# A decoder layer: the stage that makes the cross-attention queries is taken apart and its work put into the self-attention batches

## The chip, the cores and the metric

The kernel runs on one core of one Trainium2 chip. TensorE multiplies matrices into PSUM, VectorE (DVE), ScalarE (ACT) and GpSimd (POOL) do the rest, and SyncE (SP) issues every DMA. The metric is the device time of one execution in microseconds (us); the lower, the better.

## The reference

Eight batches of 256 tokens of 128 numbers pass one decoder layer: causal self-attention with 16 heads of 8 numbers, cross-attention to 1601 context rows per batch, and a mixture of eight experts. What matters here is the second:

```
x = x + attn(_layernorm(x), WQ_w, WQ_b, ...)                       # self-attention
Q = _split_heads(_layernorm(x) @ wq + bq)                          # the cross queries
K = _split_heads(ctx @ wk + bk);  V = _split_heads(ctx @ wv + bv)
attn = softmax(Q K^T / sqrt(8) + log(weights + 1e-20))
x = x + (attn @ V) @ wo + bo
x = x + ffn(_layernorm(x))
```

The cross queries of a batch need x after the self-attention of that batch, and nothing of other batches.

## The kernel before

The program is a row of stages (`nc.Block()`), and at the end of each all five engines, SyncE included, meet at a barrier: self projection, self-attention, **query stage**, cross-attention, experts. Within a stage each engine runs its own list in the order in which it is written, and waits on semaphores.

Queries and keys are used as products of bf16 parts: a float32 value is split into three bf16 parts, and six products of parts (`NPROD`) are stacked along the rows of one matmul. For this the parts go out to scratch memory in HBM (`scr_qs`, `scr_ks`) and are loaded back stacked: each part is stored once for every product that uses it, so six stores a batch.

*Self-attention* (`self_attention_stage`, L590) runs eight batches, each of eight units (u = 0 to 7). A unit has a block of scores (L732, L736), their exponential on ScalarE (L796), and values (L705). Between these stand small jobs that share a ring of three PSUM banks (`self_ring`, L561): in units 0 and 1 the context's keys for cross-attention (L138) and the last group's sums (L500), in 2 and 3 the output, in units 2 to 4 the **row scores of the next batch** (L681, L686), whose maxima VectorE takes (L854), GpSimd splits (L815 to L822) and SyncE puts into the operands (L638, "maxima rows"), and in units 5 to 7 the context's values (L146, added up by VectorE in L164) and sums. Beside it GpSimd makes the context keys' rest (L186) and third part (L191). x of batch b-1 is ready in unit 3 of batch b (L545), and its layer norm statistics are taken in unit 6 (L295).

SyncE's list for batch b: the self operands of batch b+1 (L257, L260 twice), its values (L631), context b+1 (L105), the six stores of the context keys b-1 (L120) and one of values (L123), the maxima rows (L638).

*The query stage* (`query_stage`, L913) takes all 2048 tokens at once: the rest of the statistics, the root, sixteen normalisations (L317), transposes (L337), the projection (L949), scaling and the three parts, over VectorE and ScalarE. SyncE meanwhile loads the first batch's cross keys of all four groups (`load_cross_keys`, L269, L272) and stores the first 512 tokens' parts (L251). GpSimd adds the output bias to x (L970).

*Cross-attention* first loads queries and values of the first batch (L1102, L1106), and TensorE starts with the row scores of group 0 (L1150) once all seven loads of that group have landed:

```
NL = 7
pe.wait_ge(load_in[0], 16 * NL)
```

## Time and profile before

| | us |
|---|---|
| median of 3 runs | 1007.37 (1005.86 to 1008.13) |
| the profiled execution | 1006.71 |
| its span on the core | 1004.9 |
| self-attention, begins about | 57.6 |
| query stage, begins about | 254 |
| cross-attention, begins about | 271 |
| expert stage, begins about | 839 |

The span is the part of the execution that the profile shows from its first to its last instruction; all times inside it are counted from its start. The rows in a section below name the source line (L681 is line 681 of the kernel before), the engine and the tensors written and read. Tensors named `e_w...` in self-attention are its operand stacks, which lie in memory lent by the expert weights.

### The profile page before, as it was taken

What the parts mean: (1) busy time and instruction counts of PE and PEld (TensorE: products, weight loads), DVE (VectorE), ACT (ScalarE), POOL (GpSimd) and SP (SyncE); (2) the same over time, 40 slices, a digit from 0 to 9 for tenths busy, and PEclk for the clock granted to TensorE, in tenths of its full rate; (3) what the DMA queues carried; (4) which work ended last, traced back from release to release, by engine and by line L of the source; (5) the groups of instructions that cost most, each with busy time, mean ns of one, the idle gap of its engine ahead of it and who ended that gap; (6) DMA issues with size and microseconds to landing.
All of it is one profiled execution on the core that took longest, in us unless ns stands there. A gap on an engine that the chain in (4) does not pass through costs nothing. (4 is left out here: it accounts for less than half of the span.)

```text
span 1004.9 us, 25449 instructions
## 1 busy us (share of the span) xinstructions
PE 916.1 (91%) x8712; PEld 453.3 (45%) x8720; DVE 801.1 (80%) x1738; ACT 595.6 (59%) x697; POOL 160.6 (16%) x231
## 2 busy tenths in 40 slices
PE   1749999999389999999999999999999997999998
PEld 1425555555212333333333333333333325888887
DVE  7955777775589999999999999999999923755554
ACT  2414445445305777888878878788788795422221
POOL 8546223334100000000000000000000003200000
PEclk9978999999759999999999999999999996999999
DMA  5370777777752324242424232423232100000000
GB/s 164 125 204 24 244 240 250 239 247 231 198 175 99 78 42 81 42 81 40 79 40 79 43 76 44 75 45 74 46 73 59 23 2 2 1 11 1 10 10 11
DMA packets 55050, 90.68 MB, mean 90 GB/s; under 512 B 8289, under 2 KB 39265, under 8 KB 54617
## 3 DMA queue, kind: packets, MB, share of 16 engines
q1 hardware_dynamic: 55000, 90.04, 34.1%
q8 instruction: 30, 0.49, 0.2%
q14 instruction: 20, 0.16, 0.1%
HBM read 50.46 MB, written 37.98 MB: 88 GB/s over the span
## 5 line engine op out<-in xcount | busy, mean ns | idle before, releaser
L1274 ACT ACTIVATE x_probs<-S 128x1024 f32<-128x1024 f32 (+1 forms) x416 | 424.0, 1026 | 132.2 <-PE S L1201 120.5
L1311 DVE TENSOR_REDUCE x_pmax<-ring 128x1 f32<-128x512 f32 x768 | 476.1, 680 | 21.4 <-PE ring L1150 20.9
L1177 PE MATMUL U<-x_probs,x_v 128*9 128x256 f32 (+1 forms) x3328 | 258.4, 382 | 2.0 <-ACT x_u L1265 0.4
L1150 PE MATMUL ring<-x_k,x_q 51*128 51x512 bf16 x768 | 205.2, 394 | 19.7 <-DMA x_v<-scr_v 10.8
L1201 PE MATMUL S<-x_q,x_k 54*128 54x256 bf16 (+1 forms) x1664 | 164.9, 276 | 0.6 <-ACT x_probs L1274 0.4
L1201 PEld LDWEIGHTS S<-x_q,x_k 54*128 54x128 bf16 (+1 forms) x1664 | 48.9, 96 | 161.3 <-issue 117.8
L1150 PEld LDWEIGHTS ring<-x_k,x_q 51*128 51x128 bf16 x768 | 64.2, 94 | 88.2 <-DVE x_pmax L1311 54.9
L796 ACT ACTIVATE s_probs<-S 128x1024 f32<-128x1024 f32 x64 | 51.6, 811 | 80.2 <-PE S L736 79.0
L1533 ACT ACTIVATE e_silu<-S 128x512 f32<-128x512 f32 x64 | 38.3, 598 | 100.7 <-PE S L1468 100.7
L1177 PEld LDWEIGHTS U<-x_probs,x_v 128*9 128x9 f32 (+1 forms) x3328 | 49.9, 88 | 100.9 <-issue 72.6
L1288 POOL TENSOR_TENSOR x_mparts<-x_nmax,x_zero 128x8 bf16<-128x8 f32 x32 | 6.4, 201 | 510.5 <-DVE x_nmax L1321 510.5
L854 DVE TENSOR_REDUCE s_nmax<-ring 128x2 f32<-128x512 f32 (+1 forms) x96 | 59.7, 682 | 15.4 <-PE ring L686 11.5
L1581 DVE TENSOR_TENSOR e_hid<-S,e_silu 128x512 f32<-128x512 f32 x64 | 44.0, 691 | 25.5 <-PE S L1468 22.1
L1490 PEld LDWEIGHTS ring<-e_wd,e_hid 128*128 128x128 f32 x512 | 61.9, 191 | 2.4
L1490 PE MATMUL ring<-e_wd,e_hid 128*128 128x128 f32 x512 | 62.1, 275 | 0.0
L1468 PE MATMUL S<-e_x_part,e_wg_part 128*128 (+1 forms) x192 | 58.1, 411 | 1.2 <-DVE e_hid L1581 1.2
L1627 DVE SCALAR_TENSOR_TENSOR e_res<-ring,e_r_cw,e_res 128x128 f32 (+1 forms) x112 | 31.5, 344 | 31.9 <-PE ring L1490 31.9
L1468 PE MATMUL S<-e_x_part,e_wu_part 128*128 (+1 forms) x192 | 54.6, 393 | 0.0
L1468 PEld LDWEIGHTS S<-e_x_part,e_wu_part 128*128 128x128 f32 x192 | 36.5, 190 | 8.0
L186 POOL TENSOR_TENSOR c_rest<-c_keys,c_k 128x1601 f32<-128x1601 f32 x8 | 25.8, 3225 | 88.0 <-ACT c_k L176 88.0
L164 DVE TENSOR_TENSOR c_v<-ring,c_bv 128x128 f32<-128x128 f32 (+1 forms) x128 | 25.0, 256 | 17.5 <-PE ring L146 17.4
L1468 PEld LDWEIGHTS S<-e_x_part,e_wg_part 128*128 128x128 f32 x192 | 34.5, 193 | 7.2 <-DVE e_hid L1581 1.9
(175 smaller groups left out, 930.1 us busy)
## 6 DMA issues: line engine op xcount, KB each, us to landing
scr_ks<-c_k SPq DMA_DIRECT2D x48, 400.2 KB, 6.5
x_k<-scr_ks SPq DMA_DIRECT2D x64, 300.2 KB
scr_v<-c_v SPq DMA_DIRECT2D x8, 936.0 KB, 7.9
x_v<-scr_v SPq DMA_DIRECT2D x32, 234.0 KB
c_ctx<-in_ctxT SPq DMA_DIRECT2D x8, 800.5 KB, 7.0
e_wd<-scr_ks_self SPq DMA_DIRECT2D x8, 384.0 KB, 4.2
x_q<-scr_qs SPq DMA_DIRECT2D x64, 48.0 KB
scr_qs_self<-x_k SPq DMA_DIRECT2D x10, 256.0 KB, 3.7
```

Source lines behind the costliest of these rows:

```text
L796: act.activation(probs[:, u % 4, :, 0:w], S[:, u % 2, :, 0:w], ACT.Exp)\
L854: dve.tensor_reduce(out, ring[r][:].rearrange("p (n k) -> p n k", n=cnt), AX.X, ALU.max, negate=True).then_inc(drained, 1)
L1150: pe.matmul(ring[r][:], qb[g][rows, j, qt * P:(qt + 1) * P], kb[g][rows, j, RW * c:RW * (c + 1)], start=True, stop=True)\
L1177: mm = pe.matmul(U[32 * t:32 * t + VW, 0:T], vv[g][0:m, kt, t, :], probs[0:m, (g * KT + kt) % 4, par, j * T:(j + 1) * T], start=(kt == 0), ...
L1201: mm = pe.matmul(S[0:m, u % 2, par, j * T:(j + 1) * T], kb[g][rows, j, kt * P:kt * P + m], qb[g][rows, j, :], start=True, stop=True)
L1274: act.activation(probs[0:m, u % 4, :, :], S[0:m, u % 2, :, :], ACT.Exp)\
L1311: dve.tensor_reduce(pmax[i][:, par, TT * j + qt, c:c + 1], ring[r][:], AX.X, ALU.max).then_inc(drained, 1)
L1468: mm = pe.matmul(out, stationary(i), moving(j), start=(n == 0), stop=(n == len(PAIRS) - 1))
L1490: mm = pe.matmul(yb[e % 2][:, t * D:(t + 1) * D], hid[(FT * e + f) % 4][:, t * P:(t + 1) * P], wd[:, e, f, :], start=(f == 0), stop=(f == ...
L1533: act.activation(act_out[k % 2][:], gate[k % 2], ACT.Silu).then_inc(silued, 1)
L1581: dve.tensor_tensor(hid[k % 4][:], upb[k % 2], act_out[k % 2][:], ALU.mult)\
L1627: dve.scalar_tensor_tensor(out=res[:, one, :].rearrange("p t d -> p (t d)"), in0=yb[e % 2][:, t * D:(t + 1) * D], scalar=r["cw"][:, one, e ...
```

## The change

The query stage is gone. In its place a class `Queries` holds small tiles, and each self batch b does part of the work of two earlier ones: for batch b-1 the statistics (unit 5, VectorE), the root (GpSimd, as a power of -0.5, in place of ScalarE's square root), the normalisation (unit 6, VectorE), the transposes (unit 7, TensorE, into the free half of the bank of sums), and the bias on x (GpSimd); for batch b-2 the projection (unit 1, TensorE, again in the bank of sums), scaling (VectorE), the three parts (four operations of 128x256 on GpSimd), and the six stores (SyncE). Batches 6 and 7 are finished behind the last batch.

The cross keys of the first batch, and now its queries too, are loaded in the last self batch: groups 0 and 1 ahead of the context stores of batch 6, groups 2 and 3 behind them. Cross-attention waits for six loads of a group in place of seven, and for the values on a semaphore of their own where they are used. The query weights are loaded at the start of self-attention. The first two batches and the last two are written out, and four run in a loop; before, the first and last were written out and six ran in the loop.

```diff
+def load_cross_queries(sp, scr, stacks, b, g):
+    toks = slice(b * T, (b + 1) * T) if isinstance(b, int) else bass.ds(b * T, T)
+    for par in range(2):
+        sp.dma_start(stacks.qb[g][HALF * par:HALF * par + PROWS, :, :],
+                     scr["qs"][DK * par:DK * (par + 1), :, 2 * g:2 * g + 2, toks]
+                     .rearrange("d r n t -> (d r) n t")).then_inc(stacks.loaded[g], 16)
...
+    def store(self, sp, scr, stored, c):
+        toks = slice(c * T, (c + 1) * T) if isinstance(c, int) else bass.ds(c * T, T)
+        sp.wait_ge(self.split, c * 4 + 4)
+        for r in range(NPROD):
+            sp.dma_start(scr["qs"][:, r, :, toks], self.part[Q_PART[r] - 1]).then_inc(stored, 16)
...
+    def vector_stats(self, dve, x, c):
+        dve.sem_inc(self.seen_out, 1)
+        for n in range(TT):
+            dve.bn_stats(self.st[:, n, :], self.tile(x, c, n)).then_inc(self.counted, 1)
+        dve.wait_ge(self.counted, c * TT + TT)
+        dve.sem_inc(self.seen_stats, 1)
+        for n in range(TT):
+            dve.bn_aggr(self.mv[:, n, :], self.st[:, n, :]).then_inc(self.stats, 1)
+    def vector_norm(self, dve, x, c):
+        dve.wait_ge(self.rooted, c + 1)
+        for n in range(TT):
+            dve.tensor_scalar(self.xn[:, n, :], self.tile(x, c, n), self.mv[:, n, 0:1], self.rs[:, n:n + 1],
+                              ALU.subtract, ALU.mult).then_inc(self.ready, 1)
...
+    def tensor_turn(self, pe, bank, c, ident):
+        pe.wait_ge(self.ready, c * TT + TT)
+        for n in range(TT):
+            mm = pe.transpose(bank[:, T + n * P:T + (n + 1) * P], self.xn[:, n, :], ident[:])
+        return mm
+    def tensor_project(self, pe, drained, turned, bank):
+        pe.wait_ge(drained, turned + 1)
+        return pe.matmul(bank[:, T:2 * T], self.w[:], self.xnT, start=True, stop=True)
...
+    def pool_root(self, pool, c):
+        pool.wait_ge(self.stats, c * TT + TT)
+        pool.tensor_tensor(self.var[:], self.mv[:, :, 1], self.eps[:], ALU.add).then_inc(self.shifted, 1)
+        pool.wait_ge(self.shifted, c + 1)
+        pool.tensor_tensor(self.rs[:], self.var[:], self.power[:], ALU.pow).then_inc(self.rooted, 1)
...
+        pool.wait_ge(drained, use + 1)
+        pool.tensor_tensor(self.part[0], self.whole, self.zero, ALU.add).then_inc(self.split, 1)
+        pool.wait_ge(self.split, c * 4 + 1)
+        pool.tensor_tensor(self.rest, self.whole, self.part[0], ALU.subtract).then_inc(self.split, 1)
+        pool.wait_ge(self.split, c * 4 + 2)
+        pool.tensor_tensor(self.part[1], self.rest, self.zero, ALU.add).then_inc(self.split, 1)
+        pool.wait_ge(self.split, c * 4 + 3)
+        pool.tensor_tensor(self.part[2], self.rest, self.part[1], ALU.subtract).then_inc(self.split, 1)
...
+                queries.load(sp, io)
...
+                    if last:
+                        sp.wait_ge(next_stacks.filled, next_stacks.fills)
+                        sp.wait_ge(context.stored[0], 2 * 16 * context.STORES)
+                        sp.wait_ge(context.stored_log, 16 * MP)
+                        sp.wait_ge(q_stored, 16 * NPROD * (B - 3))
+                        for g in range(2):
+                            load_cross_keys(sp, scr, next_stacks, 0, g)
+                            load_cross_queries(sp, scr, next_stacks, 0, g)
...
                         context.store(sp, scr, b - 1, 1 - s, drained, base(b, False))
+                    if isinstance(b, int) and b == 1:
+                        context.store_log(sp, scr)
                     if last:
-                        context.store_log(sp, scr)
-                        sp.wait_ge(next_stacks.filled, next_stacks.fills)
+                        for g in range(2, G):
+                            load_cross_keys(sp, scr, next_stacks, 0, g)
+                            load_cross_queries(sp, scr, next_stacks, 0, g)
...
+                    if third_on(b):
+                        queries.store(sp, scr, q_stored, b - 2)
                 over_pairs(sp, batch)
                 context.store(sp, scr, B - 1, 1, drained, AFTER)
+                for c in (B - 2, B - 1):
+                    queries.store(sp, scr, q_stored, c)
...
+                                    if third_on(b):
+                                        def beside(bank, use=use + k):
+                                            return queries.tensor_project(pe, drained, use - TURNED, bank)
+                                elif u == 7 and not first:
+                                    def beside(bank):
+                                        return queries.tensor_turn(pe, bank, b - 1, ident)
...
+                    else:
+                        queries.pool_root(pool, b - 1)
+                    if third_on(b):
+                        queries.pool_split(pool, drained, projected, q_stored, b - 2)
                     context.pool_third(pool, s, b)
+                    if not first:
+                        queries.pool_bias(pool, x, b - 1)
...
+                        if u == 5 and not first:
+                            dve.wait_ge(drained, done)
+                            queries.vector_stats(dve, x, b - 1)
                         if u == 6 and not first:
-                            dve.wait_ge(drained, done)
-                            norm_stats(dve, next_norm, x, b - 1)
-                            if last:
-                                norm_aggregate(dve, next_norm, EARLY_TILES)
+                            queries.vector_norm(dve, x, b - 1)
...
-def query_stage(nc, io, scr, banks, x, xn, xnT, stacks, operands, ident, nm, context):```

How the instructions move. The names in the rows: `scr_qs` is the scratch for cross queries, `xn` now holds their parts, `e_wd`, `e_wg` and `e_wu` are self operands, `x_k` and `x_q` the cross operands.

SyncE, from the maxima rows of one batch (before L638) to the operand loads of the next, before:

```order
L638 DMA e_wg<-s_mrows 3x16x128 [waits s_ring_drained]
L638 DMA e_wg<-s_mrows 3x16x128
L651 REGISTER_ALU
L257 ISA [waits s_scored]
L257 DMA e_wd<-scr_ks_self 96x8x256
L260 DMA e_wu<-scr_qs_self 48x8x256
```

The same place now, from the last of the six stores that follow the maxima rows (the first of the six waits for `q_split`), between batches 5 and 6:

```order
L381 ISA
L381 DMA scr_qs<-xn 16x8x256
L702 REGISTER_ALU
L702 COMPARE_AND_BRANCH
L257 DMA e_wd<-scr_ks_self 96x8x256 [waits s_scored]
L260 DMA e_wu<-scr_qs_self 48x8x256 x2
L757 DMA s_v<-v_all 128x288 [waits s_valued]
```

The three operand loads now stand behind six stores that wait for GpSimd.

SyncE at the end of the self-attention stage, before:

```order
L120 DMA scr_ks<-c_k_0 16x8x1601 [waits c_first,x_filled]
L120 DMA scr_ks<-c_k_0 16x8x1601 [waits c_first] x2
L120 DMA scr_ks<-c_k_1 16x8x1601 [waits c_second] x2
L120 DMA scr_ks<-c_k_2 16x8x1601 [waits c_third]
L123 DMA scr_v<-c_v 128x1872 [waits s_ring_drained]
L623 UNCONDITIONAL_BRANCH
```

The same place now:

```order
L281 DMA x_q<-scr_qs 48x2x256 x2
L381 DMA scr_qs<-xn 16x8x256 [waits q_split]
L381 DMA scr_qs<-xn 16x8x256 x5
L120 DMA scr_ks<-c_k_0 16x8x1601 [waits c_first] x3
L120 DMA scr_ks<-c_k_1 16x8x1601 [waits c_second] x2
L120 DMA scr_ks<-c_k_2 16x8x1601 [waits c_third]
L123 DMA scr_v<-c_v 128x1872 [waits s_ring_drained]
L381 DMA scr_qs<-xn 16x8x256 [waits q_split]
L381 DMA scr_qs<-xn 16x8x256 x5
L381 DMA scr_qs<-xn 16x8x256 [waits q_split]
L381 DMA scr_qs<-xn 16x8x256 x5
```

Behind the last context stores stand twelve query stores, and the stage's barrier behind them; each group of six waits for its parts.

GpSimd in a loop batch, between the maxima's parts and the third key part, before:

```order
L819 REGISTER_ALU
L820 TENSOR_TENSOR s_mparts<-s_nrest,s_zero 128x2x16 [waits s_msplit]
L821 REGISTER_ALU
L822 TENSOR_TENSOR s_mparts<-s_nrest,s_mparts 128x2x16 [waits s_msplit]
L191 TENSOR_TENSOR c_k_2<-c_rest,c_k_1 128x1601 [waits c_second]
```

The same place now, from the first operation of the root:

```order
L430 TENSOR_TENSOR q_var<-q_meanvar,q_eps 128x2 [waits q_stats]
L432 TENSOR_TENSOR q_rstd<-q_var,q_power 128x2 [waits q_shifted]
L437 REGISTER_ALU
L438 REGISTER_ALU [waits x_stored0]
L439 TENSOR_TENSOR xn<-xnT 128x256 [waits s_ring_drained]
L440 ISA
L441 TENSOR_TENSOR xnT<-xnT,xn 128x256 [waits q_split]
L442 REGISTER_ALU
L443 TENSOR_TENSOR xn<-xnT 128x256 [waits q_split]
L444 REGISTER_ALU
L445 TENSOR_TENSOR xn<-xnT,xn 128x256 [waits q_split]
L191 TENSOR_TENSOR c_k_2<-c_rest,c_k_1 128x1601 [waits c_second]
```

The third key part (L191) has moved behind the root and the four query parts.

## Rows read from the trace of the kernel before

**Rows 1.** The page's head.

```profile
span 1004.9 us, 25449 instructions
```

**Rows 2.** Busy us of each engine by stretch, clock, DMA share, GB/s.

```profile
175.00:200.00 25.00, 24.19 (x210) 13.89 (x211) 18.28 (x50) 11.15 (x16) 9.65 (x7) 1.00 0.72 241
```

**Rows 3.** TensorE's timeline, one self batch: start us, us, line, operation, count.

```profile
188.62 1.61 PE L138 MATMUL ring<-c_ctx,c_wk 128*128 128x401 f32 x4
...
193.61 0.39 PE L681 MATMUL ring<-e_wd,e_wg 96*128 96x256 bf16 x2
...
208.87 0.43 PE L500 MATMUL ring<-ident,s_u 128*128 128x128 f32 x2
...
216.09 0.38 PE L681 MATMUL ring<-e_wd,e_wu 96*128 96x256 bf16 x2
```

**Rows 4.** VectorE's timeline in the same batch.

```profile
205.07 0.21 DVE L861 COPY s_mrows<-ring 96x128 bf16<-96x128 bf16 x1
207.11 1.78 DVE L164 TENSOR_TENSOR c_v<-ring,c_bv 128x128 f32<-128x128 f32 x8 [1.82 <-PE ring L146]
```

**Rows 5.** GpSimd's groups by shape: busy us, mean ns.

```profile
L191 POOL TENSOR_TENSOR c_k<-c_rest,c_k 128x1601 bf16<-128x1601 f32 x8 | 25.9, 3241 | 1.6 <-ACT c_k L180 1.6
...
L439 POOL TENSOR_TENSOR c_rest<-p_restk,x_k 128x512 bf16<-128x512 f32 x4 | 4.6, 1150 | 0.0
```

**Rows 6.** SyncE in that batch; then one load's and the old stores' lines.

```profile
209.04 0.66 SPq L257 DMA_DIRECT2D e_wd<-scr_ks_self  x1
209.79 1.36 SPq L260 DMA_DIRECT2D e_wu<-scr_qs_self  x2
...
DMA to landing us min/median/max: 3.9/4.2/4.5
...
L251 SPq DMA_DIRECT2D scr_qs<-v_all x10: 560/599/1224, 261.7 to 283.1; - x10
...
DMA to landing us min/median/max: 3.1/4.1/8.1
```

**Rows 7.** SyncE in the last self batch and in the query stage.

```profile
229.62 6.11 SPq L120 DMA_DIRECT2D scr_ks<-c_k  x6
235.78 1.04 SPq L123 DMA_DIRECT2D scr_v<-c_v  x1
...
255.55 0.37 SPq L269 DMA_DIRECT2D x_k<-scr_ks  x1
...
260.84 0.30 SPq L272 DMA_DIRECT2D x_k<-scr_lw  x1
```

**Rows 8.** The seam: last self work of VectorE, first cross work of TensorE.

```profile
253.35 0.49 DVE L295 BATCH_NORM_STATS2 q_n_stats<-x 128x6 f32<-128x128 f32 x2
...
277.55 1.03 PE L1150 MATMUL ring<-x_k,x_q 51*128 51x512 bf16 x3 [10.83 <-DMA x_v<-scr_v]
```

**Rows 9.** Start of self-attention: SyncE, then TensorE.

```profile
71.24 0.59 SPq L645 DMA_DIRECT2D s_wo<-in_swo  x1
71.87 1.66 SPq L638 DMA_DIRECT2D e_wg<-s_mrows  x2
...
76.21 0.38 PE L732 MATMUL S<-e_wg,e_wd 102*128 102x512 bf16 x1 [3.24 <-DMA e_wg<-s_mrows]
```

**Rows 10.** Normalisations on VectorE and GpSimd's work beside one of them.

```profile
16.74 4.37 DVE L317 TENSOR_SCALAR xn<-x,p_n_meanvar,p_n_rstd 128x128 f32<-128x128 f32 x1
...
16.77 4.26 POOL L206 TENSOR_SCALAR c_lw<-c_lw 8x1601 f32<-8x1601 f32 x1
...
22.12 0.33 DVE L317 TENSOR_SCALAR xn<-x,p_n_meanvar,p_n_rstd 128x128 f32<-128x128 f32 x1
```

**Rows 11.** TensorE's granted clock behind two idle stretches.

```profile
42.39 1.13 PE L400 MATMUL S<-xnT,p_wq 128*128 128x512 f32 x2 [2.60 <-ACT xnT L329]
...
42.00:48.00 6.00, 5.61 (x12) 2.60 (x13) 5.96 (x7) 1.99 (x4) 3.80 (x2) 0.72 0.97 311
76.00:86.00 10.00, 8.95 (x55) 4.73 (x55) 3.62 (x8) 4.70 (x6) 5.23 (x5) 0.66 0.00 0
```

More of the change, by code:

```diff
@@ L491, in _, with tensor_sums @@
                            .then_inc(rest_s, 1)
-def tensor_sums(pe, filled, evac, drained, use, bank, u, groups, ident):
+def tensor_sums(pe, filled, evac, drained, use, bank, u, groups, ident, beside=None):
     pe.wait_ge(evac, groups)
@@ L500, in tensor_sums @@
         mm = pe.transpose(bank[:, t * P:(t + 1) * P], u[:, t * P:(t + 1) * P], ident[:])
+    if beside is not None:
+        mm = beside(bank)
     mm.then_inc(filled, 1)
@@ L519, in tensor_output, with vector_sums @@
     mm.then_inc(filled, 1)
-def vector_sums(dve, filled, normed, drained, use, group, g, bank, rec, y):
+def vector_sums(dve, filled, normed, drained, use, group, g, bank, rec, y, beside=None):
     sums = bank[:, 0:TT * P].rearrange("p (q h c) -> p q h c", q=TT, h=4)
@@ L527, in vector_sums @@
     dve.wait_ge(normed, group + 1)
-    dve.tensor_tensor(y[:, :, 4 * DK * g:4 * DK * (g + 1)].rearrange("p q (h d) -> p q h d", h=4),
-                      sums[:, :, :, 0:DK], rec[:].unsqueeze(3).broadcast_to([P, TT, 4, DK]),
-                      ALU.mult).then_inc(drained, 1)
+    ins = dve.tensor_tensor(y[:, :, 4 * DK * g:4 * DK * (g + 1)].rearrange("p q (h d) -> p q h d", h=4),
+                            sums[:, :, :, 0:DK], rec[:].unsqueeze(3).broadcast_to([P, TT, 4, DK]), ALU.mult)
+    if beside is not None:
+        ins = beside(bank)
+    ins.then_inc(drained, 1)
 def vector_turn(dve, filled, drained, use, tiles, bank, yT):
@@ L583, in over_pairs, with third_on @@
     batch(0, 0, 0, True, False)
-    with eng.Fori(0, B // 2 - 1) as i:
-        batch(i * 2 + 1, 1, i, False, False)
+    batch(1, 1, 0, False, False)
+    with eng.Fori(0, B // 2 - 2) as i:
         batch(i * 2 + 2, 0, i + 1, False, False)
+        batch(i * 2 + 3, 1, i + 1, False, False)
+    batch(B - 2, 0, B // 2 - 1, False, False)
     batch(B - 1, 1, B // 2 - 1, False, True)
+def third_on(b):
+    return not isinstance(b, int) or b >= 2
 def self_attention_stage(nc, io, scr, ring, S4, U, x, v_all, bo, stacks, operands, mask, next_stacks,
-                         ident, identb, context, next_norm):
+                         ident, identb, context, queries):
     with ExitStack() as ctx:
@@ L838, in batch @@
                         for kind, a in self_ring(u, first, last):
+                            if kind == "sums" and u == 1:
+                                projected = n
                             n = n + 1
@@ L886, in batch, with beside @@
                             elif kind == "sums":
+                                beside = None
+                                if u == 1 and third_on(b):
+                                    def beside(bank):
+                                        return queries.vector_whole(dve, bank, b - 2)
+                                elif u == 7 and not first:
+                                    def beside(bank):
+                                        return queries.vector_turned(dve, bank)
                                 vector_sums(dve, filled, normed, drained, use + k,
-                                            b * G + a - (G if u == 1 else 0), a, ring[r], rec[a % 2], y)
+                                            b * G + a - (G if u == 1 else 0), a, ring[r], rec[a % 2], y,
+                                            beside)
                             elif kind == "turn":
@@ L1123, in _ @@
                 experts.load(sp, io)
-                sp.wait_ge(stacks.stored[1], 16 * NPROD)
+                for i in range(2):
+                    sp.wait_ge(context.stored[i], 16 * context.STORES * (B // 2 + 1))
+                sp.wait_ge(stacks.stored[0], 16 * NPROD * B)
                 def batch(b, first, last):
@@ L1166, in turn_maxima, with values @@
                       .then_inc(filled, 1)
-                def values(n, g, kt, groups):
+                def values(n, g, kt, groups, b):
                     pe.wait_ge(exped, n + 1)
+                    if kt == 0:
+                        pe.wait_ge(values_in[g], (b + 1) * 16)
                     if kt == 0 and groups is not None:
@@ L1679, in decoder_layer @@
         with ExitStack() as held:
-            context = Context(nc, held)
+            context, queries = Context(nc, held), Queries(nc, held, xn, xnT)
             cross_stacks = Stacks(
```

187 lines of the change are left out of this document (81 added, 106 removed).

## The prediction, made before the changed kernel had run

> **What bounds the kernel now.** I read the page first: the span is 1004.9 us [rows 1]. The profiled execution took 1006.71 us, 0.66 us under the median 1007.37, so a sum made against it moves to the median by adding 0.66.
>
> Second, busy time by stretch. In self-attention TensorE is busy 24.19 us of 25 and the DMA engines 72% [rows 2]; VectorE has 18.28 us, GpSimd 9.65. So work put on TensorE there costs its full time, and work put elsewhere is free only while it hands over in time.
>
> Third, TensorE's timeline over one batch. I call T0 the moment of its first row-score matmul in unit 2 (L681). It is at 193.61 in one batch and at 216.09 in the next [rows 3]: 22.48 us a batch. T0 is where TensorE needs the next batch's keys and queries, loaded by SyncE. Their last load is issued at about 210.5 and lands 4.2 us later, at 214.7 [rows 6]: 1.4 us ahead of T0, and that is all the slack SyncE has.
>
> Last, the seam. Self-attention's last VectorE work starts at 253.35, and TensorE begins the cross stage at 277.55 after 10.83 us of waiting for a value load [rows 8]. These 24 us are what the change can win from.
>
> **The change, part by part.** *Removed:* the query stage, and with it the wait for values. *Added on SyncE:* six stores of a batch's query parts at the end of every self batch from the third on, so ahead of the next batch's operand loads; four more groups of stores around the end; 24 key and query loads moved into the last batch; three weight loads at the start. *Added on GpSimd:* two tiny operations and four of 128x256, between the maxima's parts and the third key part. *Added on TensorE:* two transposes in unit 7 and one 256-column matmul in unit 1. *On VectorE:* statistics one unit earlier, two normalisations, two PSUM reads.
>
> *Start, +1.5.* SyncE goes from L645 straight to the maxima rows at 71.87, and TensorE waits 3.24 us for these until 76.21 [rows 9]. Three small loads now stand ahead. L645, of the same size, takes 0.59 plus a gap; three are 1.9 at most, and 1.05 if they go as close as the query stage's loads, 0.35 apart [rows 7]. I take 1.5.
>
> *TensorE's own work.* Two transposes are 0.43, two banks of 401 columns 1.61 [rows 3]; so 0.4 and, for 256 columns, 1.61/2 x 256/401 = 0.5. In unit 7 it also waits for the normalisation. That starts when the eight L164 end, at 207.11 + 1.78 = 208.89 [rows 4], while TensorE wants its result behind two matmuls of sums, at 208.87 + 0.43 = 209.3. Unhindered, two normalisations end at 209.5; but they meet GpSimd. The rows show how: a normalisation issued at 16.74 beside a GpSimd operation of 4.26 us took 4.37, and one alone 0.33 [rows 10]. So each waits out the GpSimd operation that runs. If these are the 0.7 us parts, the second is ready at about 209.95, with the handover 210.1: 0.8 of waiting. Batch 1 has no parts yet, and the third key part (3.24, [rows 5]) runs, as I reckon, until 209.9; with two normalisations and the handover behind it that is 1.3 of waiting. Hence batch 1 costs 0.4 + 1.3 = 1.7, and the first projection, in batch 2, 0.5. TensorE's own path for later batches is 22.48 + 0.4 + 0.8 + 0.5 = 24.2.
>
> The Trainium skill ("SBUF — State Buffer", section "SBUF: two separate sides") says that VectorE and GpSimd share one port pair under an exclusive lock held for a whole instruction. The trace agrees by its 4.37 beside 0.33.
>
> *SyncE's path, the term that decides.* From T0 the maxima leave at 205.07 + 0.21, T0 + 11.7 [rows 4]; statistics follow there at once and end near T0 + 12.4 (two took 0.49, [rows 8]; the two aggregates some 0.25). GpSimd's operations take 1.15 at 512 columns and 3.24 at 1601 [rows 5]; on that line two columns are 0.2 and 256 are 0.66. So the two tiny ones end at T0 + 13.0 with their handovers (no row shows a power operation: 0.1 at least, 1.15 as the nearest row above; I take 0.2, by the number of columns), and the four parts, 0.75 each with the gap, at T0 + 16.0. Only now may SyncE store. A store of this form (16x8 rows of one tile) occupied it 0.56 to 0.60 in the query stage [rows 6]; with register work and gaps the loop's DMAs stand 0.75 apart (209.04 to 209.79), so six take 4.7: T0 + 20.8. Then the three operand loads, the last issued 1.6 later and landing 4.2 after that: T0 + 26.85 with handovers. In the trace of before that moment did not depend on GpSimd at all: it came 1.4 ahead of need. Now the next T0 is this one + 26.85, not + 24.2, and TensorE stands 2.65 us in unit 2. Batches 3 to 6 load operands behind stores, so four intervals grow by 26.85 - 22.48 = 4.4: **+17.5**. Behind the waiting load on SyncE stand the value and context loads and seven stores, which end 8.8 us after it and still before the maxima; they cost nothing more.
>
> *The clock, +4.8.* An idle of 2.60 us before 42.39 was followed by a granted clock of 0.72 over 42 to 48 us, which is (1 - 0.72) x 2 x 6 = 3.4 us at 1.2 GHz [rows 11]; the idle of 3.24 before 76.21 [rows 9] likewise by 0.66 over 76 to 86: 6.8 us. A stall of 2.65 is just in their reach. It costs between nothing and half of 3.4 = 1.7; in units 2 to 4 VectorE hides some of it, so I take 1.2, four times.
>
> *The end, +4.6.* From the last stalled T0 SyncE works through, in order: parts ready 16.1; stores of batch 4, 4.0 (static, 0.66 each), to 20.1; their landing, 3.1 at least [rows 6], to 22.6; twelve loads at 0.35 (sixteen took 5.6, [rows 7]) or 0.5, 4.8, to 27.4; the context's seven stores, 229.62 to 236.82 = 7.2 [rows 7], to 34.6; twelve loads to 39.4; stores of batch 5 to 43.4; seven context stores to 50.6; stores of batch 6 to 54.6, landing 4.5 after the last begins (rows: 3.1 to 8.1) at 58.5; GpSimd may only then overwrite the parts, 3.0, to 61.5; stores of batch 7 to 65.5; barrier and start, 66.1. Before, the cross stage began 277.55 - 216.09 = 61.5 after that T0. TensorE's and VectorE's own tail is over by about T0 + 50 (253.35 is T0 + 37.3, and the query's chain C counts some 12), so what SyncE and GpSimd do there is uncovered: the removed stage's time is spent again in the queue, and a little more.
>
> *Nothing:* the cross stage's own work, which the change leaves as it is; its values are now waited for only where they are used, behind the first group's score rows. The batch's bias on GpSimd and the two PSUM reads on VectorE (0.4 each) lie beside TensorE's work; uncovered they would cost 1 us a batch.
>
> Sum: 1.5 + 1.7 + 0.5 + 17.5 + 4.8 + 4.6 = 30.6. 1006.71 + 30.6 = 1037.3 against the profiled run, **1038** against the median. What a measurement of this kernel can tell from no change is about 0.2%, 2 us.
>
> **The rivals.**
> *A. The third key part gets between the two normalisations* (chance 0.18). The fourth part starts at about T0 + 15.3, and the first normalisation is issued at T0 + 15.2 to 15.3. If it falls into the fourth part, the second waits 3.2 us for L191, and TensorE waits 4.1 instead of 0.8 in every unit 7 from batch 2: 27.5 a batch, with the clock 29.2, 6.7 x 4 = 26.8 in place of 22.3; with 0.9 at the end, 1043. For it: one waits per back-to-back operation. Against: a tenth of a microsecond of power operation suffices to avoid it. By the rule that whoever starts first keeps the ports for the whole instruction (the Trainium skill, "SBUF — State Buffer", section "SBUF: two separate sides") the time is 1043 if the fourth part starts first, and the forecast's if it starts last.
> *B. Stores are cheap for SyncE* (0.20). If a store occupies SyncE no longer than the query stage's loads, 0.35 [rows 7], then with register work six take 2.6, the interval is 24.75 with no clock loss, +2.3 x 4 = 9.1, and the end is 6.4 shorter: 1.5 + 1.7 + 0.5 + 9.1 - 1.8 = 11.0, 1018. Against: the same form took 0.56 at least in twelve cases.
> *C. Faster* (0.08). Operands come in time and the stage ends with its engines' work: after 253.35 come statistics, root, two normalisations, transposes, projection, parts, stores, about 12 us, to 265.4, which is 12.1 before 277.55. TensorE's additions of 0.9 a batch and the start take back 0.9 x 7 + 1.5 = 7.8: 1003. It decides where six stores take SyncE under 2.1 us and the batches' landings stay off the end; no row shows a store of this form so short. Within 0.2%: what lies between B and C, 0.03.
> *D.* Every stall keeps the clock down for 6.8 us, or the power operation costs a microsecond: 1052 and more, 0.05.
>
> **How the numbers follow.** The forecast, 1030 to 1044 by itself, has 0.46. With A (0.18), B (0.20), C and no change (0.11) and D (0.05) that is all. The range 1018 to 1050 leaves out C, half of B's lower side and most of D, about 0.2. Faster 0.08, same 0.03, slower 0.89.
>
> **What would show it.** T0 to T0 of batches 3 to 6 near 27 to 28 us, TensorE waiting in unit 2 for a load of the self operands (right) or in unit 7 for the normalisation (A) or nowhere (C). Six query stores on SyncE starting near T0 + 16, 0.75 apart. TensorE idle 20 us and more before the cross stage, which begins right after SyncE's last query store, some 66 us after the last stalled T0. The granted clock under 1.00 in the middle of self-attention. The prediction is wrong if the loads land before TensorE asks, or if the cross stage starts while SyncE still stores.

## The result, and the profile after

The changed kernel takes **1048.24 us** (median of 4 runs, 1047.79 to 1049.02) against 1007.75 of the kernel before in the same runs: a ratio of 1.0402, with a 95% interval of 1.038 to 1.0424. It is slower, as forecast, by 40.5 us where 30.6 were forecast; 1038 was the predicted time, 1050 the upper end of the range.

The head of the page and one window of the changed kernel, which answer to [rows 1] and [rows 2] (columns as there):

```profile
span 1047.2 us, 25428 instructions
```

```profile
175.00:200.00 25.00, 19.32 (x144) 10.76 (x142) 14.30 (x34) 7.09 (x11) 8.54 (x6) 0.86 0.71 223
```

TensorE was busy 24.19 us of 25 at a clock of 1.00; now 19.32 at 0.86. Its timeline shows where it stands. These are the first row-score matmuls of unit 2, the moments T0, of the batches 1 to 6 (L823 is the former L681; they answer to the rows of L681 in [rows 3]):

```profile
104.41 0.38 PE L823 MATMUL ring<-e_wd,e_wg 96*128 96x256 bf16 x2
...
129.07 0.38 PE L823 MATMUL ring<-e_wd,e_wu 96*128 96x256 bf16 x2
...
157.77 0.61 PE L823 MATMUL ring<-e_wd,e_wg 96*128 96x256 bf16 x2 [4.20 <-DMA e_wg<-scr_qs_self]
...
189.08 0.60 PE L823 MATMUL ring<-e_wd,e_wu 96*128 96x256 bf16 x2 [4.50 <-DMA e_wu<-scr_qs_self]
...
219.24 0.60 PE L823 MATMUL ring<-e_wd,e_wg 96*128 96x256 bf16 x2 [3.70 <-DMA e_wg<-scr_qs_self]
...
250.91 0.61 PE L823 MATMUL ring<-e_wd,e_wu 96*128 96x256 bf16 x2 [4.97 <-DMA e_wu<-scr_qs_self]
```

Four times TensorE stands 3.7 to 5.0 us for a load of self operands, a wait that the kernel before does not have. The intervals are 28.70, 31.31, 30.16 and 31.67 us in place of four times 22.48. SyncE's timeline of the batch whose T0 is 189.08 answers to [rows 6]: maxima rows (L764), six query stores (L381), three operand loads (L257, L260), and how long the query loads (L260) between 110 and 225 took to land:

```profile
202.76 1.61 SPq L764 DMA_DIRECT2D e_wu<-s_mrows  x2
207.75 4.34 SPq L381 DMA_DIRECT2D scr_qs<-xn  x6
212.37 0.65 SPq L257 DMA_DIRECT2D e_wd<-scr_ks_self  x1
213.12 1.35 SPq L260 DMA_DIRECT2D e_wg<-scr_qs_self  x2
...
DMA to landing us min/median/max: 4.8/5.1/5.2
```

Between the maxima rows and the stores SyncE stands 3.4 us for GpSimd. VectorE, then GpSimd, in the same batch, from the maxima copy to the third key part (they answer to [rows 4] and [rows 5]):

```profile
202.52 0.21 DVE L1026 COPY s_mrows<-ring 96x128 bf16<-96x128 bf16 x1
...
203.27 0.25 DVE L396 BATCH_NORM_AGGREGATE q_meanvar<-q_stats 128x2 f32<-128x6 f32 x2
...
206.25 1.41 DVE L401 TENSOR_SCALAR xn<-x,q_meanvar,q_rstd 128x128 f32 x2
```

```profile
203.87 0.70 POOL L432 TENSOR_TENSOR q_rstd<-q_var,q_power 128x2 f32<-128x2 f32 x1
...
206.91 0.67 POOL L445 TENSOR_TENSOR xn<-xnT,xn 128x256 bf16<-128x256 f32 x1
207.53 3.23 POOL L191 TENSOR_TENSOR c_k<-c_rest,c_k 128x1601 bf16<-128x1601 f32 x1
```

The power operation takes 0.70 us (0.2 was assumed). The granted clock around that T0, in pieces of 3 us:

```profile
189.00:192.00 3.00, 2.92 (x20) 1.77 (x20) 2.07 (x4) 0.00 (x0) 0.00 (x0) 0.50 1.00 391
192.00:195.00 3.00, 3.00 (x23) 2.28 (x16) 1.17 (x4) 2.30 (x3) 0.61 (x1) 0.57 1.03 392
195.00:198.00 3.00, 2.90 (x28) 1.43 (x27) 2.53 (x5) 0.36 (x1) 2.61 (x1) 1.00 1.05 391
```

0.50 is 1.2 GHz: after an idle of 4.50 us TensorE runs 5.6 us at half speed (all of the first 3, and (1 - 0.57) x 2 of the next 3), though it is busy all the time. Measured the same way, the clock stayed low for 6.1, 5.6, 6.1 and 5.1 us behind the four stalls. The transposes of that batch in unit 7 come 18.63 us after its T0:

```profile
207.71 0.44 PE L416 MATMUL ring<-ident,xn 128*128 128x128 f32 x2 [0.96 <-DVE xn L401]
```

The end of the stage, SyncE, then GpSimd, then the first cross matmul, which answers to [rows 8]:

```profile
292.99 3.77 SPq L381 DMA_DIRECT2D scr_qs<-xn  x6
296.80 5.86 SPq L120 DMA_DIRECT2D scr_ks<-c_k  x6
...
306.03 13.06 SPq L381 DMA_DIRECT2D scr_qs<-xn  x12
```

```profile
302.98 0.72 POOL L439 TENSOR_TENSOR xn<-xnT 128x256 bf16<-128x256 f32 x1 [10.39 <-DMA scr_qs<-xn]
```

```profile
319.78 0.61 PE L1238 MATMUL ring<-x_k,x_q 51*128 51x512 bf16 x2 [9.60 <-PEq L749]
```

The cross stage begins at 319.78 in place of 277.55, 42.2 us later; the span is 42.3 longer, and the two profiled executions (1049.02 and 1006.71 us) lie as far apart, where the medians lie 40.5 apart. So the whole loss arises before the cross stage. Measured in the terms of the sum:

| | forecast | measured |
|---|---|---|
| start, read at batch 1's T0 (103.57 before, 104.41 now) | 1.5 | 0.84 |
| batch 1 (22.63 before, 24.66 now) | 1.7 | 2.03 |
| four stalled intervals, projection and clock included | 22.8 | 31.95 |
| end, last stalled T0 to cross stage (61.46 before, 68.87 now) | 4.6 | 7.41 |
| sum | 30.6 | 42.2 |

### The profile page after: what moved, and what is told of

The parts are those of the page before. It is cut to its first block and busy times, and to the rows that moved or that the text cites. A ratio compares the mean times of both kernels' runs of the same rounds, so it can differ in the third digit from the quotient of the medians.

```text
span 1047.2 us, 25428 instructions
## 1 busy us (share of the span) xinstructions
PE 924.2 (88%) x8728; PEld 458.7 (44%) x8728; DVE 808.0 (77%) x1740; ACT 585.6 (56%) x681; POOL 190.8 (18%) x289
## 5 line engine op out<-in xcount | busy, mean ns | idle before, releaser
L1238 PE MATMUL ring<-x_k,x_q 51*128 51x512 bf16 x768 | 205.4, 394 | 18.6 <-PEq L749 9.6
L1238 PEld LDWEIGHTS ring<-x_k,x_q 51*128 51x128 bf16 x768 | 64.2, 94 | 87.1 <-DVE x_pmax L1401 54.9
L940 ACT COPY s_u<-U 128x256 f32<-128x256 f32 x32 | 11.9, 371 | 49.1 <-PE U L847 49.1
L823 PE MATMUL ring<-e_wd,e_wg 96*128 96x256 bf16 (+1 forms) x128 | 23.3, 293 | 17.3 <-PEq L476 9.0
```

Source lines behind the costliest of these rows:

```text
L1238: pe.matmul(ring[r][:], qb[g][rows, j, qt * P:(qt + 1) * P], kb[g][rows, j, RW * c:RW * (c + 1)], start=True, stop=True)\
```

## The experiments

Theory: the self operand loads come late because they stand behind the query stores in SyncE's list, which wait for parts that GpSimd makes behind the root; and the end is a chain of SyncE's list and GpSimd's waits for landed stores. Rivals: the DMA engines are what is full; VectorE and GpSimd hold each other up, and that decides; the weights' place at the start matters.

**Loads ahead of the stores.**

```diff
-                        sp.wait_ge(scored, SU * b)
-                        load_self_operands(sp, scr, stacks, b + 1, 1 - s)
...
+                    if not (isinstance(b, int) and b >= B - 2):
+                        sp.wait_ge(scored, SU * (b + 1))
+                        load_self_operands(sp, scr, stacks, b + 2, s)
                     if third_on(b):
                         queries.store(sp, scr, q_stored, b - 2)
```

> SyncE issues the three self operand loads of batch b+2 at the end of batch b, right behind the maxima rows and ahead of the six query stores; nothing else changes, the stores and their bytes are all there. Theory (the loads are late because they stand behind the stores, which wait for GpSimd): the loads leave when the last scores of the batch are done, T0 + 17.2, are issued by T0 + 18.9 and land by T0 + 23.5, ahead of the next T0 at T0 + 24.4. TensorE waits for no load in unit 2, its clock stays at 1.00, the four intervals of 28.7 to 31.7 become 24.3 to 24.7, and the time is 1048.2 - 24 = 1024 us (1019 to 1030). Rival (the loads are late because the DMA engines are busy with the stores' small packets): they still land 5 us and more after their issue, behind T0, and the time stays above 1034.

Measured: 1024.43 us, ratio to before 1.0171 (1.0154 to 1.0188). SyncE, and TensorE: the transposes of unit 7 in two batches that follow each other, with the T0 between them:

```profile
193.22 0.68 SPq L257 DMA_DIRECT2D e_wd<-scr_ks_self  x1
...
195.62 4.33 SPq L381 DMA_DIRECT2D scr_qs<-xn  x6
```

```profile
170.12 0.44 PE L416 MATMUL ring<-ident,xn 128*128 128x128 f32 x2 [1.06 <-DVE xn L401]
...
177.80 0.38 PE L824 MATMUL ring<-e_wd,e_wu 96*128 96x256 bf16 x2
...
194.45 0.44 PE L416 MATMUL ring<-ident,xn 128*128 128x128 f32 x2 [0.97 <-DVE xn L401]
```

An interval is 24.33; the stalls are gone, and the clock was 1.00 in every window of 25 us from 150 to 250. 23.8 of the 40.5 us are the place of three loads in a list, with the halved clock that each stall brings. The same stores with the same bytes make TensorE wait for no load there.

The run also shows what the low clock costs by itself. From T0 to the transposes in unit 7 TensorE does the same work in both kernels, and no load is waited for on the way: 16.65 us here (177.80 to 194.45), 18.63 in the same batch of the changed kernel. Over the four batches the difference is 2.0 to 2.2 us each, 8.5 in all.

**The same loads issued by ScalarE.**

```diff
+                    if not (isinstance(b, int) and b >= B - 2):
+                        load_self_operands(act, scr, stacks, b + 2, s)
```

> The changed kernel with the three self operand loads issued by ScalarE behind its last exponential of a batch, in place of SyncE; SyncE's stores and everything else stay. Theory (only the place in SyncE's list made the loads late): TensorE waits for no load in unit 2, intervals of 24.4, 1024 us as with the loads ahead of the stores (1020 to 1029). Rival (ScalarE pays the 2 us of issuing with late exponentials): TensorE waits for exponentials in units 0 and 1, and the time is above 1030.

Measured: 1023.84 us, the median of five executions. Four of them took 1023.2 to 1024.6 us. The fifth, the profiled one, took 2663 us at a granted clock of 1.00; what held it up stays open.

> The kernel with the self operand loads issued by ScalarE once more, for its trace: one of its five executions took 2663 us, and it was the profiled one, with TensorE at less than half its pace through the whole program. Theory (a disturbance of that execution, not of the kernel): 1024 us, no wait for a load in unit 2, intervals of 24.4. Rival (the kernel itself has such executions): again far above 1024.

Measured: 1023.54 us, in two executions of 1024.11 and 1022.97. ScalarE's queue, and the landing of its query loads (L260) between 110 and 225:

```profile
193.07 0.60 ACTq L257 DMA_DIRECT2D e_wd<-scr_ks_self  x1
...
DMA to landing us min/median/max: 4.4/4.6/5.2
```

ScalarE had an idle gap there anyway (its next exponential came at 196.38, after an idle of 2.86), so the issuing cost nothing. The loads land as fast as those that SyncE issues ahead of its stores (median 4.6 in both), so it was the list and not SyncE's or the DMA engines' pace. (The Trainium skill, "DMA: Bandwidth & Descriptors", section "Issuing engines are not separate DMA queues", says that another issuing engine saves only the time of initiating. The trace agrees on the landing, 4.6 and 4.6. The 24 us won here are not that saved time: SyncE wins as much, 1024.43, when it issues the same loads ahead of its stores.)

**Twelve half stores.**

```diff
         for r in range(NPROD):
-            sp.dma_start(scr["qs"][:, r, :, toks], self.part[Q_PART[r] - 1]).then_inc(stored, 16)
+            for t in range(TT):
+                half = slice(c * T + t * P, c * T + (t + 1) * P) if isinstance(c, int) else \
+                    bass.ds(c * T + t * P, P)
+                sp.dma_start(scr["qs"][:, r, :, half], self.part[Q_PART[r] - 1][:, t * P:(t + 1) * P])\
+                  .then_inc(stored, 16)
```

> The changed kernel with each of a batch's six query stores cut into two of 128 tokens: the same bytes, twelve DMAs. Theory (what a store costs here is SyncE's time for one DMA, 0.72 with its gap, not its bytes): the loads stand 6 x 0.72 = 4.3 us further back, the intervals go from 30.5 to 34.8, and at the end 24 more DMAs of 0.65 stand in the list: 1048.2 + 4 x 4.3 + 15.6 = 1081 us (1073 to 1088). The granted clock falls for the same 6 us behind each stall as before, so a longer stall costs its own length and no more. Rival (bytes set the price): under 1055.

Measured: 1078.96 us, 30.7 more. SyncE's list in the batch whose T0 is 198.43, the next T0, and the clock behind 198.43:

```profile
216.47 8.72 SPq L384 DMA_DIRECT2D scr_qs<-xn  x12
225.47 0.64 SPq L257 DMA_DIRECT2D e_wd<-scr_ks_self  x1
```

```profile
198.43 0.60 PE L827 MATMUL ring<-e_wd,e_wu 96*128 96x256 bf16 x2 [8.23 <-DMA e_wu<-scr_qs_self]
...
231.81 0.61 PE L827 MATMUL ring<-e_wd,e_wg 96*128 96x256 bf16 x2 [7.54 <-DMA e_wg<-scr_qs_self]
```

```profile
198.40:201.40 3.00, 2.97 (x20) 1.77 (x20) 2.12 (x4) 0.00 (x0) 0.00 (x0) 0.50 0.98 389
201.40:204.40 3.00, 2.91 (x27) 1.81 (x19) 1.78 (x6) 2.30 (x3) 0.66 (x1) 0.88 1.03 370
```

From the first store to the first load SyncE needs 9.0 us in place of 4.6: a store's price is its issue, 0.73 each at half the bytes (8.72 for twelve) as 0.72 before (4.34 for six). The end grew by 14.4 (last stalled T0 at 266.07, cross stage at 349.30). The first of the four intervals grew by 3.9 (32.64 in place of 28.70). The three between stalled T0s average 33.96 (164.19 to 266.07) in place of 31.05: 2.9 more, not 4.4. Part of the difference is the clock, and there my expectation failed: behind an idle of 8.23 us it was low for 3.7 us (3 us at 0.50, then 0.88 over 3, worked out between the two levels). Behind the four stalls of this run, 7.5 to 8.2 us long, it was 3.7 to 4.5 us, where the changed kernel has 5.1 to 6.1 behind 3.7 to 5.0. That makes some 1.0 of the missing 1.5 us, an estimate (half of 5.9 less 4.0, the means of the first three stalls of each kernel); the rest stays open.

**A multiplication for the power operation.**

```diff
-        pool.tensor_tensor(self.rs[:], self.var[:], self.power[:], ALU.pow).then_inc(self.rooted, 1)
+        pool.tensor_tensor(self.rs[:], self.var[:], self.power[:], ALU.mult).then_inc(self.rooted, 1)
```

> GpSimd multiplies the shifted variance by the constant in place of raising it to the power -0.5 (another result: the cross queries are scaled wrongly). The power operation took 0.70 us, the addition of the same shape ahead of it 0.20. Theory (statistics, root, parts, stores, loads and the next T0 are one chain): 0.5 us less in each of the four intervals of SyncE's chain, 0.5 in unit 7 of batches 1 and 2, and 0.5 at the end: 1048.2 - 3.5 = 1044.7 us. Rival (SyncE's stores alone, or the clock, set the interval): within 1 us of 1048.2.

Measured: 1044.42 us (1041.85 to 1045.95), 3.8 less (3.5 expected), as if the chain from statistics to the next T0 were one piece. How well the two sizes agree is in part luck: the executions lie 4.1 us apart, and the profiled one, the shortest, is 7.2 under that of the changed kernel, with four low stretches of the clock of 3.4 us each in place of four of 5.1 to 6.1. In one batch rival A happened, with the root 0.5 us shorter; VectorE, GpSimd and TensorE there:

```profile
172.74 3.94 DVE L401 TENSOR_SCALAR xn<-x,q_meanvar,q_rstd 128x128 f32 x2
...
173.40 3.21 POOL L191 TENSOR_TENSOR c_k<-c_rest,c_k 128x1601 bf16<-128x1601 f32 x1
176.74 0.20 PEld L416 LDWEIGHTS ring<-ident,xn 128*128 128x128 f32 x2 [3.74 <-DVE xn L401]
```

The third key part got between the two normalisations, and they took 3.94 in place of 1.41. TensorE's next wait for a load was then 0.20: the one delay lay for the most part inside the other. The interval was 30.09, beside 28.24, 27.19 and 28.78 for the other three.

**Query weights behind the first maxima rows.**

```diff
-                queries.load(sp, io)
                 maxima_rows(SA, 0)
+                queries.load(sp, io)
```

> The three weight loads (query weights, their bias, output bias) stand behind the first maxima rows in SyncE's list in place of ahead of them. Theory: the maxima rows leave 1.5 us earlier, TensorE's wait of 4.89 before its first scores is 3.3 again, and the time is 1048.2 - 1.6 = 1046.6 us. Rival: VectorE now waits for these loads before batch 0 and gives the gain back: 1048 or more.

Measured: 1048.43 us (1046.2 to 1050.49), no gain that this measurement can tell. TensorE's first scores did begin 1.54 earlier (76.85, changed kernel 78.39), but batch 1's transposes in unit 7 only 0.49 (120.91, changed kernel 121.40).

**Parts made early.** GpSimd splits in the idle time ahead of the keys' rest, and SyncE stores ahead of the maxima rows.

```diff
+                        queries.pool_split(pool, drained, projected, q_stored, b - 2)
                     context.pool_rest(pool, s, b, first)
...
-                    if third_on(b):
-                        queries.pool_split(pool, drained, projected, q_stored, b - 2)
                     context.pool_third(pool, s, b)
```

> GpSimd makes the four query parts of a batch at the start of the next list entry, ahead of the context keys' rest, where it idled 13 to 14 us, in place of behind the root; SyncE stores them behind the context stores, ahead of the maxima rows, so the operand loads follow the maxima rows directly as they did in the kernel before. Stores and bytes are the same. Theory (the parts' place on GpSimd and the stores behind them made the loads late): no wait for a load in unit 2. GpSimd's third key part (3.23 us) now starts right behind the root in every batch, as it did in batch 1 alone, where TensorE waited 1.62 in unit 7 in place of 0.96; so the interval is 24.4 + 0.65 = 25.0 in place of 30.5, and the stores of batch 5 land earlier, which frees 2 us at the end: 1048.2 - 4 x 5.4 - 2 = 1024.5 us (1020 to 1030). If VectorE and GpSimd did not exclude each other, the unit 7 wait would be 0.2 and the time 1016.

Measured: 1022.43 us, ratio 1.0137 (1.0109 to 1.0166). No stall for a load is left. The normalisation now always meets the third key part:

```profile
192.00 1.78 DVE L164 TENSOR_TENSOR c_v<-ring,c_bv 128x128 f32<-128x128 f32 x8 [1.02 <-PE ring L146]
192.00 3.22 POOL L191 TENSOR_TENSOR c_k<-c_rest,c_k 128x1601 bf16<-128x1601 f32 x1
...
193.69 1.86 DVE L401 TENSOR_SCALAR xn<-x,q_meanvar,q_rstd 128x128 f32 x2
...
195.61 0.62 PE L416 MATMUL ring<-ident,xn 128*128 128x128 f32 x2 [1.42 <-DVE xn L401]
```

**And the bias ahead of the third key part**, so that GpSimd waits for the normalisation in place of working beside it.

```diff
-                    context.pool_third(pool, s, b)
                     if not first:
                         queries.pool_bias(pool, x, b - 1)
+                    context.pool_third(pool, s, b)
```

> As the run with the early split, and the bias on x, which waits for the normalisation, stands ahead of the third key part on GpSimd, so that GpSimd is idle while VectorE normalises. Theory (normalisations are held up by whatever GpSimd runs at that moment): two normalisations take 0.66, TensorE's wait in unit 7 falls from 1.6 to 0.3 in batches 1 to 6, and the time is 1024.5 - 6 x 1.3 = 1016.5 us (1013 to 1020). Rival (the normalisation waits for the eight additions of context values and nothing else): the wait stays at 0.9 or more and the time within 3 us of the other run.

Measured: 1011.04 us, ratio 1.0037 (1.0024 to 1.0051): 11.4 less than with the early parts alone, for two swapped calls, where 8 was expected.

```profile
189.67 0.59 DVE L401 TENSOR_SCALAR xn<-x,q_meanvar,q_rstd 128x128 f32 x2
...
190.32 0.44 PE L416 MATMUL ring<-ident,xn 128*128 128x128 f32 x2 [0.15 <-DVE xn L401]
...
191.23 3.23 POOL L191 TENSOR_TENSOR c_k<-c_rest,c_k 128x1601 bf16<-128x1601 f32 x1
```

Two normalisations take 0.59 alone and 1.86 beside the third key part. The eight additions before them, which read PSUM, took 1.78 beside the same GpSimd operation, as ever. Most of the 3 us beyond the expected can be put down to the clock. One window each, first of the run with the early parts, then of this one:

```profile
175.00:200.00 25.00, 22.88 (x188) 12.97 (x188) 17.71 (x50) 10.09 (x13) 11.81 (x13) 0.93 0.73 218
```

```profile
175.00:200.00 25.00, 24.06 (x209) 13.90 (x208) 18.85 (x55) 11.10 (x15) 13.17 (x16) 1.00 0.82 252
```

With 1.42 of idle in unit 7 the clock fell in some batches (that batch took 26.27, 195.61 to 221.88, where its neighbours took 24.65 to 24.79); with 0.15 it never did. The profiled execution with the early parts has two such falls, behind 195.61 and behind 246.53, with 3.4 us at the low clock each, which costs at most 1.7 each. In batch 7, which the expectation left out, the wait fell too, from 2.05 to 0.22. (The Trainium skill, "SBUF — State Buffer", section "SBUF: two separate sides", names as VectorE's locking operations those in a two-port mode and those with two SBUF inputs. The rows agree: the additions, one input of which is in PSUM, were not held; the normalisations from SBUF were. Which of the two kinds a normalisation is, they do not show.)

**Two sets of parts.** Part tiles and store counts for even and odd batches.

```diff
-        self.part = [xn[:, TT + j, :].bitcast(BF16) for j in range(3)]
+        self.parts = [[xn[:, TT + 3 * i + j, :].bitcast(BF16) for j in range(3)] for i in range(2)]
...
-            pool.wait_ge(stored, c * (16 * NPROD))
+        pool.wait_ge(stored[i], half * (16 * NPROD))
```

> Even and odd batches get part tiles of their own, each with its own count of landed stores, so GpSimd may split batch 6 while the stores of batch 5 are out, and batch 7 while those of batch 6 are. Theory (the end is a chain of SyncE's stores, their landing, and GpSimd's next parts): both splits are done before SyncE ends the context stores at 303.8; twelve stores of 0.66 follow without a gap, and the cross stage begins at 303.8 + 8 = 312 in place of 319.8: 1048.2 - 7.8 = 1040.5 us (1037 to 1044). Self-attention's intervals are unchanged. Rival (the stage ends when the stores' bytes are through, whoever waits for whom): no gain beyond 1 us.

Measured: 1043.05 us (1039.52 to 1045.32), 5.2 less where 7.7 was expected. In the profiled execution the end, last stalled T0 (249.07) to cross stage (313.97), is 64.9 in place of 68.9. GpSimd still waits 7.10 us, before the parts of batch 7, for the stores of batch 5, whose tiles it takes; but these parts are ready at 305.14, before SyncE comes to them. SyncE waits for no part any more, but its last stores ran slower:

```profile
301.98 11.31 SPq L381 DMA_DIRECT2D scr_qs<-xn  x12
...
293.00:302.00 9.00, 1.85 (x4) 0.79 (x4) 1.88 (x7) 0.00 (x0) 1.86 (x4) 0.50 1.05 304
```

Twelve took 11.31, 0.94 each, where six took 3.77 in the changed kernel, 0.63 each. The first four took 1.1 to 2.3 each, the later ones 0.6. The DMA engines had been full just before (share 1.05), which speaks for the rival having a part. But a full share alone does not lengthen the issue: ahead of the six that took 0.63 each in the changed kernel it was 1.05 as well (289 to 293 us). What held up the four stays open.

**The end taken over the barrier**, on top of the loads ahead of the stores and the two sets. In the cross stage:

```diff
                 sp.dma_start(wo[:], io["xwo"]).then_inc(w_in, 16)
+                context.store(sp, scr, B - 1, 1, None, None)
+                queries.store(sp, scr, stacks.stored, B - 2, 0)
                 maxima_rows(XA, 0)
+                queries.store(sp, scr, stacks.stored, B - 1, 1)
...
+                queries.pool_split(pool, None, None, stacks.stored, B - 1, 1, B // 2)
+                queries.pool_bias(pool, x, B - 1)
                 split(0)
```

> The run with the operand loads ahead of the stores (1024.4), with part tiles for even and odd batches, and with what nobody needs at once taken over the barrier into the cross stage: the context stores of batch 7 and the query stores of batches 6 and 7 on SyncE, the parts and the bias of batch 7 on GpSimd, all beside the 16 us of the first row scores. Theory (the end is SyncE's list): the barrier opens when TensorE's and VectorE's own chain of batch 7 is done, 12 us behind the last transposes of unit 7 in place of 32 to 33: 1024.4 - 19 = 1005 us (1002 to 1011). Rival (the DMA engines' backlog sets it, busy share 1.0 over 20 us before the barrier): the values or keys of group 0 land late in the cross stage and most of the gain is given back there: above 1013.

Measured: 1004.68 us, ratio 0.9966 (0.9955 to 0.9978); 19.75 less than the run with the loads ahead, 19 expected; the two sets, 5.2 us by themselves, are in it. The first cross matmul:

```profile
274.12 1.01 PE L1242 MATMUL ring<-x_k,x_q 51*128 51x512 bf16 x3 [0.85 <-PEq L750]
```

It stands 0.85 for the barrier (9.60 in the changed kernel), and TensorE waits for no transfer in the 25 us behind it.

**All of them**: early parts, bias first, two sets, the end over the barrier, weights late.

> Early split and bias first, part tiles for even and odd batches, the end taken over the barrier, and the query weights loaded behind the first maxima rows. Theory (the parts of the cost add up): the 1005 of the run with the deferred end, less 6 x 0.7 in unit 7, less 0.8 at the start: 1000 us (996 to 1005), under the 1007.2 of the kernel before. Rival (the deferred end already is bound by DMA, or the early stores delay the maxima rows): 1005 or more.

Measured: **998.10 us** (994.98 to 999.18), ratio to the kernel before 0.9891 (0.9871 to 0.9911). It is faster than the kernel before by 1.1%, clear of noise, and than the changed kernel by 4.8%. TensorE's unit 7 and the start of the cross stage:

```profile
190.59 0.44 PE L417 MATMUL ring<-ident,xn 128*128 128x128 f32 x2 [0.15 <-DVE xn L402]
...
214.08 0.44 PE L417 MATMUL ring<-ident,xn 128*128 128x128 f32 x2
...
267.40 1.01 PE L1245 MATMUL ring<-x_k,x_q 51*128 51x512 bf16 x3 [0.85 <-PEq L750]
```

An interval is 23.49, which is 1.0 over the 22.48 of before: what TensorE's own additions cost. The cross stage begins at 267.40, 10.15 before 277.55, and the time is 9.3 less.

## Why the prediction was right in kind and short in size

*What bounds the kernel; the slack of SyncE.* Right. The wait for the loads appeared in exactly the four batches named, and two kernels that only free the loads from the stores' place win 24 us.

*Start, +1.5.* The mechanism was there (TensorE's first wait 4.89 in place of 3.24), its weight was not: of 2.2 us at the first scores 0.84 were left a batch later, and loading the weights late changed nothing measurable. A delay ahead of a stretch where TensorE waits anyway is partly taken up by those waits; which one took it up was not tried.

*TensorE's own work; batch 1, +1.7.* Measured 2.03 for the batch; its wait for the normalisation was 1.62 in place of 1.3. In the other batches it was 0.92 to 1.15 in place of 0.8.

*SyncE's path, the term that decides: right chain, short by 2 to 3 us a batch.* From T0 at 189.08, forecast and measured:

| | forecast | measured |
|---|---|---|
| maxima copied | 11.7 | 13.65 |
| aggregates done | 12.4 | 14.4 |
| root done | 13.0 | 15.5 |
| parts done | 16.0 | 18.5 |
| first operand load issued | 20.8 | 23.3 |
| next T0 | 26.85, with the clock 28.05 | 30.16 |

The six stores with their gaps, 4.6 against the 4.7 of the forecast, were right, and so were the parts. Three terms were mis-sized. The power operation took 0.70, not 0.2; the run with a multiplication gave 3.8 us back. The loads landed in 5.1 at the median, not 4.2; with loads ahead of the stores it was 4.6, so about half of this excess goes with the stores just issued, and the rest is not explained. And the clock, in the next paragraph.

*The clock, +4.8.* It cost 1.2 in the forecast, and by the maxima copy 13.65 - 11.7 = 1.95 in this batch. The working had the stall at 2.65, "just in their reach"; at 3.7 to 5.0 it lay well inside. The terms feed one another: a slower unit 2 to 4 makes the maxima late, the parts, the stores, the loads, and the next stall longer. Without the stalls the clock stayed at 1.00. Beside that run the low clock costs 2.0 to 2.2 us from each stalled T0 to unit 7, 8.5 in all against the 4.8 of the forecast; the fourth of these lies behind the last stalled T0, in the end. So it was taken at little more than half its size: the term rested on 3.4 us at the low clock, and 5.1 to 6.1 were measured.

*The end, +4.6.* Measured 7.4. 2.3 of it were there at its beginning: the parts of batch 4 were ready 18.4 after T0, not 16.1. Then the second twelve loads took 6.8 us in place of 4.8, behind context stores with the DMA engines full:

```profile
280.00:290.00 10.00, 8.25 (x86) 5.25 (x84) 6.03 (x27) 5.77 (x9) 8.05 (x8) 1.00 1.04 320
```

And the parts of batch 6, taken as ready, waited 10.39 us for landed stores and held SyncE until 306.03. Two landings shorter than assumed gave part of it back. One step was wrong in kind: TensorE's own tail was put at T0 + 50, independent of the queue. It ended at 310.2, T0 + 59.3, because GpSimd makes the root of batch 7 behind the parts of batch 6 and so behind that wait. Hence TensorE stood 9.60 us at the barrier, not 20 and more. That the removed stage's time is spent again in the queue was right: with two sets and the end over the barrier, 19.75 us come back.

*The rivals.* B and C did not occur: no store was cheap, 0.73 even at half the size. A did not occur in the changed kernel, but it did in one batch of the run with a multiplication. There TensorE waited 3.74 in unit 7 and then hardly at all for the load, as the rival's working has it. D named two causes, a clock that stays down longer and a power operation that costs more. Both happened in part, and with the slower landing they brought the time near its bound of 1052.

## What to carry to other kernels

Before work is put into an idle engine, follow each new transfer to the list in which it is issued, and ask what stands behind it there. The idea of this change was sound, and a few orders and one set of buffers decided between +4.0% and -1.1%. A step is best put where its engine idles and its input has long been there (the early parts), not where the list happens to have room. A stage's barrier should wait for what the next stage reads first, and for nothing else.

When a stall is forecast, size it again with the halved clock that follows it: here that clock cost about 2 us behind each stall of 3.7 to 5.0 us, and each delay inside such a loop comes back in the next batch.

## What the runs showed of the hardware

- TensorE's clock fell to 1.2 GHz behind idle stretches as short as 1.42 us in one batch and not in two others with the same idle. Behind the four stalls of 3.7 to 5.0 us of the changed kernel it stayed low for 5.1 to 6.1 us of busy work; behind four of 7.5 to 8.2 us (twelve half stores) for 3.7 to 4.5; behind one of 4.23 us (multiplication) for 3.4. So the length of the idle alone does not tell the price.
- GpSimd's power operation on 128x2 elements takes 0.70 us, an addition or multiplication of that shape 0.20.
- A store of this form costs SyncE 0.72 with its gap at 256 tokens and 0.73 at 128, but 0.94 each for the last twelve with two sets. The share of the DMA engines just before was 1.05 there, and 1.05 also where six took 0.63 each.
- VectorE's additions from PSUM take 1.78 for eight, beside a GpSimd operation or not; two normalisations from SBUF take 0.59 alone, 1.86 beside a 3.22 us operation and 3.94 when it starts between them.
